# Softmax of two attentions: subtraction and row sums on VectorE, one exponential per 16 heads on ScalarE, and new instruction orders

### Which function is being tuned?

```python
# layer 0 (called A below)
Q, K, V = split(q @ W_q), split(k @ W_k), split(v @ W_v)          # 16 heads of 16
scores = where(mask, einsum('bhqd,bhkd->bhqk', Q, K) / sqrt(16), -1e9)
attn = softmax(scores, axis=-1)                                    # 256 x 77 per head
x = x + tanh(g) * (merge(attn @ V) @ W_o)
x = x + tanh(g) * fp4_linear(silu(fp4_linear(x, w_gate)) * fp4_linear(x, w_up), w_down)
# layer 1 (called B below)
q, k = rope(layer_norm(x) @ Wq + bq), rope(layer_norm(ctx) @ Wk + bk)   # 16 heads of 64
scores = where(valid, einsum('bhqd,bhkd->bhqk', q, k) / sqrt(64), -inf)
attn = softmax(scores, axis=-1)
x = x + tanh(g) * (merge(attn @ v) @ Wo + bo)
x = x + tanh(g) * butterfly_ffn(layer_norm(x))                     # Gelu between two dense matrices
```

### Which lines change?

The maximum stays on VectorE. VectorE then adds the negated maximum, spread over the 77 columns of each head, to the 16 heads in PSUM and writes the result into SBUF, 128 x 1232. From there one ScalarE instruction exponentiates all 1232 columns in place. VectorE sums each head's row, takes the reciprocal and multiplies. The banks of the scores are waited for by the subtraction's semaphore (sub) in place of the exponentials' (p). All four order strings differ. The same edit stands in the pieces a_o and b_o, which wait for sub where they waited for p.

```diff
@@ -573,15 +573,10 @@
                      A[1][0:K, 0:D].rearrange("p (g e n) -> p g e n", g=H // 2, e=2), a.v)
 
-            def scores(s, banks, nm, sm, p_, t):
-                def piece(i):
-                    act.wait_ge(s.max, T * i + t + 1)
-                    for r in range(4):
-                        for n in range(QH):
-                            h = QH * r + n
-                            last = nc.scalar.activation(p_[:, t, h * K:(h + 1) * K], banks[r][:, n * K:(n + 1) * K], ACT.Exp,
-                                                        bias=nm[:, t, h:h + 1], accum_out=sm[:, t, h:h + 1])
-                        last.then_inc(s.p, 1)
+            def scores(s, p_, t):
+                def piece(i):
+                    act.wait_ge(s.sub, T * i + t + 1)
+                    nc.scalar.activation(p_[:, t, :], p_[:, t, :], ACT.Exp).then_inc(s.p, 1)
                 return piece
...
@@ -816,9 +811,9 @@
                         if isinstance(i, int):
                             pe.wait_ge(c_mask, 3)
+                    if t:
+                        pe.wait_ge(a.sub, T * i + 1)
                     for r in range(4):
-                        if t:
-                            pe.wait_ge(a.p, 4 * T * i + r + 1)
                         mm(A[r][:, 0:QH * K], identb[:, :], bc(maskneg[:, t, :], 1, QH), True, False)
...
@@ -830,7 +825,7 @@
                 pe.wait_ge(s.pn, T * i + t + 1)
                 if n < 2:
-                    pe.wait_ge(s.p, 4 * T * i + 5 + n)
+                    pe.wait_ge(s.sub, T * i + T)
                 if n >= 2:
...
@@ -963,9 +958,9 @@
                         pe.wait_ge(b.q, G * j + G)
                         pe.wait_ge(b.len, j + 1)
+                    if t:
+                        pe.wait_ge(b.sub, T * j + 1)
                     for r in range(4):
-                        if t:
-                            pe.wait_ge(b.p, 4 * T * j + r + 1)
                         mm(Bk[r][:, 0:QH * K], onesb[32 * r:32 * r + 1, :], bc(lrow[32 * r:32 * r + 1, :], 1, QH), True, False)
...
@@ -1171,18 +1166,25 @@
                 last.then_inc(done, 1)
 
-            def top(s, ps, nm, t):
-                def piece(i):
+            def top(s, st, ps, nm, p_, t):
+                def piece(i):
+                    st.at(T * i + t)
                     dve.wait_ge(s.s_ps, T * i + t + 1)
-                    V.tensor_reduce(out=nm[:, t, :].rearrange("p (r h) -> p r h", r=4), axis=AX_X, op=ALU.max, negate=True,
-                                    in_=by_head(ps)).then_inc(s.max, 1)
+                    m4 = nm[:, t, :].rearrange("p (r h) -> p r h", r=4)
+                    st.did(V.tensor_reduce(out=m4, axis=AX_X, op=ALU.max, negate=True, in_=by_head(ps)))
+                    st.sync()
+                    V.tensor_tensor(p_[:, t, :].rearrange("p (r h k) -> p r h k", r=4, k=K), by_head(ps), bc(m4, 3, K),
+                                    ALU.add).then_inc(s.sub, 1)
+                    st.end()
                 return piece
 
             def share(s, st, sm, rl, p_, t):
                 def piece(i):
                     st.at(T * i + t)
-                    dve.wait_ge(s.p, 4 * T * i + 4 * t + 4)
+                    dve.wait_ge(s.p, T * i + t + 1)
                     p3 = p_[:, t, :].rearrange("p (h k) -> p h k", k=K)
+                    st.did(V.tensor_reduce(out=sm[:, t, :], in_=p3, axis=AX_X, op=ALU.add))
+                    st.sync()
                     st.did(V.reciprocal(rl[:, t, :], sm[:, t, :]))
...
@@ -1387,20 +1390,20 @@
 
 ORDER_PE = (
-    "a_fT:1 b_pt0:2 a_gu0:1 a_gu1:1 b_pt1:2 b_pt2:2 b_pt3:2 b_o0:2 b_pt4:2 a_gu2:1 b_pt5:2 b_o1:2 b_pt6:2 b_pt7:2 "
-    "a_gu3:1 b_o2:2 a_T:0 b_o3:2 b_y0:2 b_y1:2 a_qkv:0 b_fT:2 a_hT0:1 b_e0:2 a_d0:1 b_e1:2 b_e2:2 a_hT1:1 b_e3:2 "
-    "a_d1:1 a_s0:0 b_c0:2 b_c1:2 b_cT:1 b_T:1 a_s1:0 b_k:1 b_v:1 a_pt0:0 b_q0:1 b_q1:1 b_q2:1 a_pt1:0 b_q3:1 a_o:0 "
-    "b_s0:1 a_y0:0 a_y1:0 b_s1:1 ")
+    "a_gu3:1 b_pt1:2 b_pt2:2 a_T:0 b_pt3:2 b_pt4:2 b_o0:2 b_pt5:2 b_pt6:2 b_o1:2 a_qkv:0 b_pt7:2 b_o2:2 b_o3:2 "
+    "a_hT0:1 b_y0:2 a_d0:1 a_hT1:1 b_y1:2 a_d1:1 a_s0:0 b_fT:2 b_e0:2 a_s1:0 b_e1:2 b_e2:2 b_e3:2 a_pt0:0 a_pt1:0 "
+    "a_o:0 b_cT:1 b_T:1 a_y0:0 a_y1:0 b_c0:2 b_c1:2 b_k:1 a_fT:0 b_v:1 b_q0:1 b_q1:1 b_q2:1 b_q3:1 a_gu0:0 a_gu1:0 "
+    "b_s0:1 a_gu2:0 b_s1:1 b_pt0:1 ")
 ORDER_DVE = (
-    "a_st:0 a_nm:0 b_cst:1 a_gu1:1 a_gu2:1 a_hq0:1 a_gu3:1 b_y0:2 b_y1:2 b_fst:2 b_fnm:2 a_qkv:0 a_hq1:1 a_d0:1 "
-    "b_cnm:1 a_d1:1 b_st:1 a_s0:0 b_nm:1 b_c0:2 b_c1:2 a_n0:0 a_s1:0 b_k:1 a_n1:0 b_v:1 b_q0:1 b_q1:1 b_q2:1 b_q3:1 "
-    "b_s0:1 a_y0:0 a_y1:0 a_fst:0 a_fnm:0 b_s1:1 b_n0:1 b_n1:1 a_gu0:0 ")
+    "a_st:0 a_gu0:1 b_s0:2 a_gu1:1 b_n0:2 b_s1:2 a_gu2:1 b_n1:2 a_nm:0 a_gu3:1 a_hq0:1 a_hq1:1 b_cst:1 b_cnm:1 "
+    "a_qkv:0 a_d0:1 b_y0:2 b_y1:2 b_fst:2 a_d1:1 b_fnm:2 a_s0:0 a_s1:0 a_n0:0 a_n1:0 b_st:1 b_nm:1 a_y0:0 a_y1:0 "
+    "a_fst:0 a_fnm:0 b_c0:2 b_c1:2 b_k:1 b_v:1 b_q0:1 b_q1:1 b_q2:1 b_q3:1 ")
 ORDER_ACT = (
-    "a_s1:1 a_pt0:1 a_pt1:1 a_oT:1 b_s0:2 a_fT:1 b_s1:2 b_pt0:2 a_gu0:1 b_pt1:2 b_pt2:2 b_pt3:2 a_gu1:1 b_pt4:2 "
-    "b_pt5:2 b_oT0:2 b_pt6:2 a_gu2:1 b_pt7:2 b_oT1:2 b_oT2:2 a_T:0 a_gu3:1 b_oT3:2 a_qkv:0 b_fT:2 a_hT0:1 b_e0:2 "
-    "b_e1:2 a_hT1:1 b_e2:2 b_e3:2 a_s0:0 b_cT:1 b_T:1 ")
+    "a_fT:1 a_gu0:1 a_gu1:1 b_s0:2 a_gu2:1 b_s1:2 a_gu3:1 b_pt0:2 b_pt1:2 b_pt2:2 b_pt3:2 b_pt4:2 b_oT0:2 a_T:0 "
+    "b_pt5:2 b_oT1:2 b_pt6:2 a_qkv:0 b_pt7:2 b_oT2:2 a_hT0:1 b_oT3:2 a_hT1:1 b_fT:2 b_e0:2 a_s0:0 b_e1:2 b_e2:2 "
+    "a_s1:0 a_pt0:0 a_pt1:0 b_e3:2 a_oT:0 b_cT:1 b_T:1 ")
 ORDER_POOL = (
-    "a_fst:1 a_st:0 b_fst:2 b_cst:1 b_st:1 ")
+    "b_st:2 a_fst:1 a_st:0 b_cst:1 b_fst:2 ")
 
```

More of the change, by code:

```diff
@@ L88, in __init__ @@
         self.s_ps = sem("a_s_ps")
-        self.max = sem("a_max")
+        self.sub = sem("a_sub")
         self.p = sem("a_p")
@@ L134, in __init__ @@
         self.s_ps = sem("b_s_ps")
-        self.max = sem("b_max")
+        self.sub = sem("b_sub")
         self.p = sem("b_p")
@@ L660, in _ @@
                            "a_oT": a_oT,
-                           **{f"a_s{t}": scores(a, A, nm0, sm0, pa, t) for t in range(T)},
-                           **{f"b_s{t}": scores(b, Bk, nm1, sm1, pbf, t) for t in range(T)},
+                           **{f"a_s{t}": scores(a, pa, t) for t in range(T)},
+                           **{f"b_s{t}": scores(b, pbf, t) for t in range(T)},
                            **{f"a_pt{t}": a_pt(t) for t in range(T)},
@@ L848, in a_o @@
                 pe.wait_ge(a.pt, 8 * i + 8)
-                pe.wait_ge(a.p, 4 * T * i + 4 * T)
+                pe.wait_ge(a.sub, T * i + T)
                 for c in range(C):
@@ L986, in piece @@
                     if g < 2:
-                        pe.wait_ge(b.p, 4 * T * j + 7 + g)
+                        pe.wait_ge(b.sub, T * j + T)
                     if g >= 2:
@@ L1194, in residual @@
                                        op0=ALU.mult, op1=ALU.add).then_inc(done, 1)
-            c_ast, c_anm, c_ashare = chain("a_st", 4), chain("a_nm", 1), chain("a_share", 1)
+            c_ast, c_anm, c_ashare = chain("a_st", 4), chain("a_nm", 1), chain("a_share", 2)
             c_afst, c_afnm, c_agu, c_ahq = chain("a_fst", 4), chain("a_fnm", 11), chain("a_gu", 1), chain("a_hq", 9)
             c_bcst, c_bst, c_bk, c_bq = chain("b_cst", 3), chain("b_st", 4), chain("b_k", 6), chain("b_q", 4)
-            c_bshare, c_bfst = chain("b_share", 1), chain("b_fst", 4)
+            c_atop, c_btop = chain("a_top", 1), chain("b_top", 1)
+            c_bshare, c_bfst = chain("b_share", 2), chain("b_fst", 4)
             def a_st(i):
@@ L1368, in _ @@
                            "b_fst": b_fst, "b_fnm": b_fnm,
-                           **{f"a_s{t}": top(a, psA, nm0, t) for t in both},
-                           **{f"b_s{t}": top(b, psB, nm1, t) for t in both},
+                           **{f"a_s{t}": top(a, c_atop, psA, nm0, pa, t) for t in both},
+                           **{f"b_s{t}": top(b, c_btop, psB, nm1, pbf, t) for t in both},
                            **{f"a_n{t}": share(a, c_ashare, sm0, rl0, pa, t) for t in both},
```

### Where does the old version spend its time?

One profiled execution on the slowest core, in us unless ns is written; L12 is line 12 of the kernel. 1 busy time (PEld: TensorE's weight loads), 2 busy tenths in 40 slices (PEclk: granted clock), 3 DMA queues, 4 the chain that ended last, 5 costly groups with the idle time before them and its releaser, 6 DMA issues.

```text
span 1708.6 us, 27420 instructions
## 1 busy us (share of the span) xinstructions
PE 1464.5 (86%) x9604; PEld 1114.2 (65%) x9604; DVE 1044.8 (61%) x2256; ACT 749.9 (44%) x2923; POOL 95.7 (6%) x120
## 2 busy tenths in 40 slices
PE   4476799898989899898989899898989899898867
PEld 2354567576767667676767767675767667675746
DVE  3576666656575766656675765656576766666441
ACT  1351545454454544454444544454443444454222
POOL 0000000010100000010100000010101000000100
PEclk8697889898989989898989999898989999898968
DMA  9052000000000000000000000000000000000000
GB/s 161 30 83 99 11 1 7 11 6 10 0 16 0 16 0 6 10 6 10 6 10 0 16 0 6 10 6 10 6 10 0 16 0 6 10 8 0 7 1 7
DMA packets 37301, 26.32 MB, mean 15 GB/s; under 512 B 17820, under 2 KB 35532, under 8 KB 37018
## 3 DMA queue, kind: packets, MB, share of 16 engines
q1 hardware_dynamic: 33178, 22.75, 5.7%
q10 hardware_dynamic: 4096, 3.22, 0.6%
HBM read 19.66 MB, written 6.30 MB: 15 GB/s over the span
## 4 chain that ended last, share of the span: by engine, by line
issue 49%; PE 33%; DVE 9%; POOL 4%; ACT 2%; SPq 1%; DMA 0%; POOLq 0%; ACTq 0%; DVEq 0%
PE psB L675 15%; PE psA L675 12%; PE psB L678 4%; PE psA L678 2%; ACT BB L582 1%; POOL XB L462 1%; POOL XB L466 1%; SPq L363 1%; DVE am L1057 1%; DVE AB L1073 1%; DVE AB L1066 1%; DVE xn_a L1077 1%; DVE AB L1075 1%; POOL rs_f L439 1%; POOL rs_g L439 1%
## 5 line engine op out<-in xcount | busy, mean ns | idle before, releaser
L582 ACT ACTIVATE AB<-psA,nm 128x77 f32<-128x77 f32 x512 | 157.5, 360 | 97.1 <-DVE nm L1177 97.1
L582 ACT ACTIVATE BB<-psB,nm 128x77 f32<-128x77 f32 x512 | 157.4, 365 | 85.8 <-DVE nm L1177 85.8
L485 ACT ACTIVATE BB<-psB 128x512 f32<-128x512 f32 (+4 forms) x210 | 117.9, 585 | 142.7 <-PE psB L678 98.4
L485 ACT ACTIVATE AB<-psA 77x512 f32<-77x512 f32 x144 | 78.5, 589 | 155.4 <-PE psA L678 107.7
L582 ACT ACTIVATION_READ_ACCUMULATOR BB<-psB,nm 128x1 f32 x512 | 126.8, 248 | 0.0
L675 PE MATMUL psB<-xT_b,wexp 128*128 128x256 f32 x512 | 124.7, 394 | 1.1 <-ACT xT_b L485 0.7
L582 ACT ACTIVATION_READ_ACCUMULATOR AB<-psA,nm 128x1 f32 x512 | 124.0, 242 | 0.0
L1332 DVE SCALAR_TENSOR_TENSOR BB<-psB,bq,rope 128x256 f32<-128x256 f32 x256 | 106.0, 477 | 24.8 <-PE psB L675 24.8
L678 PE MATMUL psB<-ident,BB 128*77 128x128 f32 x512 | 86.0, 307 | 40.3 <-ACT BB L582 29.3
L1193 DVE SCALAR_TENSOR_TENSOR XB<-psB,tg,XB 128x256 f32<-128x256 f32 x64 | 30.9, 482 | 145.0 <-PE psB L675 145.0
L675 PE MATMUL psB<-wcon,BB 128*128 128x256 f32 x528 | 118.4, 383 | 0.9 <-ACT BB L654 0.9
(11 more groups left out here) (175 smaller groups left out, 2598.8 us busy)
## 6 DMA issues: line engine op xcount, KB each, us to landing
xa<-in_x SPq DMA_DIRECT2D x16, 256.0 KB, 2.8
out<-XB SPq DMA_DIRECT2D x16, 256.0 KB, 2.2
ctx_a<-in_ctx SPq DMA_DIRECT2D x16, 77.0 KB
ctx_b<-in_ctx SPq DMA_DIRECT2D x16, 77.0 KB
scr_up<-early SPq DMA_DIRECT2D x1, 1028.0 KB, 3.9
BB<-scr_up SPq DMA_DIRECT2D x8, 128.5 KB, 6.2
wexp<-in_L_ffn_W_exp ACTq DMA_DIRECT2D x1, 1024.0 KB, 11.1
XB<-in_L_ffn_W_con SPq DMA_DIRECT2D x8, 128.0 KB, 6.3
```

The source lines that it names most:

```text
L485: nc.scalar.activation(dst, src, ACT.Copy).then_inc(s, 1)
L582: last = nc.scalar.activation(p_[:, t, h * K:(h + 1) * K], banks[r][:, n * K:(n + 1) * K], ACT.Exp, bias=nm[:, t, h:h + 1], accum_out=sm[: ...
```

### What were the times without the change?

| | |
|---|---|
| median of three runs | 1707.03 us (1702.59 to 1708.12) |
| the profiled execution, its own time | 1710.41 us |
| its span | 1708.6 us |
| TensorE busy (PE) | 1464.5 us, 86% |
| VectorE busy (DVE) | 1044.8 us, 61% |
| ScalarE busy (ACT) | 749.9 us, 44% |
| GpSimd busy (POOL) | 95.7 us, 6% |
| mean granted TensorE clock | 0.900 of full speed |
| B's maxima on VectorE (L1177, psB) | 32, first at 207.1 us, last at 1652.2 us |
| ScalarE table loads from 800 to 1000 us | 4, 1283 ns each |

### What was expected?

TensorE was taken to set the pace in the steady loop. Per element +0.2 + 2 + 1.2 - 2.5 = +0.9 us of wait, times 16 = +14 us, less some 9 us at start and drain, gave 1712 us, range 1655 to 1750.

### What happened to the run time?

Change in run time: +1.3%.

The changed kernel takes 1726.76 us (median of four runs, 1725.52 to 1732.09) against 1706.91 us before: the ratio is 1.0127 (of the means; the two medians alone give 1.0116), 95% interval 1.0099 to 1.0155. It is slower by 1.3%. The profiled execution has a span of 1723.7 us; the granted clock is 0.909 of full speed, 0.900 before.

A forecast was written before the change was run, and what follows sets the result against it.

The forecast's parts named there:

- ScalarE's relief is mostly off the path: Change takes far less off the path than off ScalarE; score banks held about 2.9 us instead of 6.4.
- The second attention, 5.7 us of wait per element in place of 5.5: TensorE waits 3.7 us before first transposes, 0.5 before second scores, 1.5 before second transposes: 5.7 against 5.5 us.
- The first attention, 2 us of new wait: Six table loads replace two, and four VectorE passes run in a row, delaying its transposes by about 2 us per element.
- Keys and rope, 1.2 us of new wait: Keys and rope stand behind quantisation and residuals on VectorE, adding 1.2 us of TensorE wait per element.
- Small waits hidden, 2.5 us: About 2.5 us per element of small waits, for residuals, rope and normalised rows, go behind other work.
- 9 us saved at start and drain: At start and drain, where shorter softmax chains count in full, some 9 us are saved over the run.
- The busy time taken as unchanged: The forecast summed only TensorE's waits and the start and drain saving, with no term for changed matmul time.
- The strongest way to the other side: Shorter bank hold shrinks the 5.5 us wait to 2, no new waits: 56 us less, 1651 us; chance of faster 0.40.

### Why was the prediction right in its range, and where its sum was wrong?

The prediction was 1712 us, 5 us above the kernel before, with a range of 1655 to 1750 and slower (0.46) slightly ahead of faster (0.40). It added 0.9 us of new wait per element and took 9 us off at start and drain. The time is 1726.8 us, against 1706.9 us before, a ratio of 1.0127 (1.0099 to 1.0155).

- **The main cause.** The change costs more at the first attention than it gives at the second. The new order leaves TensorE 5.45 us of matmuls between the first attention's second scores and its transposes, while each block's softmax takes four VectorE passes of 1.44 us in place of two, and on ScalarE the second block's exponentials stand behind two table loads of 1.28 us and four Gelus. TensorE waits there 2.5 us per element for VectorE's normalisation, where it waited only for copies before (0.7 us), and in three turns of four it falls to half clock on top. Over the run, waits at the first attention's transposes and products rose from 11.7 to 65.0 us and their busy time from 131.8 to 160.8 us. Two things in that chain were taken out, each enough to bring the kernel below the 1707 us of before: with the second block's exponentials ahead of two Gelu pieces on ScalarE, and so one pair of 1.28 us table loads and 1.57 us of Gelus out of the chain, the kernel took 1674.2 us, and those matmuls were busy 137.0 us; without VectorE's row sums in both attentions it took 1648.1 us. Without those of the second attention alone it took 1715.4 us, so it is the first attention that decides.
- **ScalarE's relief is mostly off the path: right.** It is busy 164.9 us less. What reaches TensorE is the shorter hold of the banks, 2.9 us as predicted: the second attention's second scores wait 10.3 us for it over the run, where they had waited 59.5 us. The exponentials' real pace, one in 0.30 us, was the right price of the old chain. The sum had no term for the matmuls behind these waits: the second attention's scores were busy 74.6 us in place of 121.8, as they run together and at the full clock.
- **The second attention, 5.7 us of wait per element in place of 5.5: right in sum (5.8 measured), wrong in its parts.** The first transposes wait 5.3 us and not 3.7. The 1.5 us expected ahead of the second transposes do not show: the gate matmuls between ran at half clock and covered them. With those matmuls moved into the long gap, the second wait appeared (58.5 us over the run) and the time stayed at 1728.2 us. The gap follows from VectorE's chain.
- **The first attention, 2 us of new wait: right cause, too small.** 2.5 us for the normalisation and 0.8 us for copies of transposed weights, where 0.7 us had been. The half clock behind it, 29.0 us over the run, was not in the sum.
- **Keys and rope, 1.2 us of new wait: wrong.** TensorE has no such wait in the loop after; the projections cover VectorE's work on the keys.
- **Small waits hidden, 2.5 us: wrong in net.** About 1.9 us vanished (second layer's normalised rows, rope, quantised rows), but 2.0 us of others came: 0.7 for the transposed rows ahead of the dense layer, 0.7 for the transposed output of the first attention, 0.6 for copies. With the terms above, waits rose by about 3 us per element, from 9 to 12, and not by 0.9.
- **9 us saved at start and drain: wrong.** TensorE's idle time rose by 1.2 us before 180 us, by 7.6 us from 180 to 280 us and by 1.9 us after 1580 us; 2.4 us per 100 us of this is the rise in the loop itself.
- **The busy time taken as unchanged: wrong, and it hid the errors above.** The sum gave TensorE 14 - 9 = 5 us more of idle time; it idles 41.9 us more, but its matmuls take 26.8 us less. Part of this is clock, by an estimate from windows of 1 us 12 us: before, the clock fell in every turn at four waits of 0.8 to 1.0 us and one of 1.95 us within 12 us, for about 14 us; after, in every turn at the one gap of 5.4 us, for 7 to 10 us, and in three turns of four at the first attention. The rest fits the four length-mask matmuls that no longer start one by one. These two kinds of error partly cancelled; that 1712 came within 15 us of 1726.8 is luck.
- **The strongest way to the other side, 1651 us with the wait shrunk and no new ones: did not come.** The second attention's wait did not shrink. The kernel without row sums (1648.1 us), whose output is no softmax, and the one with two ScalarE pieces exchanged (1674.2 us) show that about this much room lay in the waits and the clock behind them.
- **Softmax and order taken apart.** The new softmax with the old orders took 1766.4 us, the old softmax with the new orders 1923.4 us, both slower than the 1726.8 us of the two together. In these runs an order was worth something only with the durations it was made for.

### What carries over to other kernels?

When work moves from an idle engine to a fuller one, count the passes between a result and the matmul that waits for it, not the engine's total: four 1.44 us passes per element were worth 79 us here, while 165 us saved on ScalarE did not make the kernel faster. Before such a change is given up, look at what stands between the links of the new chain on every engine: two pieces exchanged on ScalarE turned 1.3% slower into 2.2% faster. Price a wait of TensorE with what the clock does behind it: in two runs each microsecond of idle time taken away came with 1.0 and 1.4 us less of busy time, and in a third, where the waits that stayed met the half clock more often, with 0.6 us more.

### What did the runs show of the hardware?

**The clock can fall at one and the same waits in one turn and not in the next.** The first attention's matmuls with V (x32) in two turns of the changed kernel, with the same waits of 0.84, 0.78 and 1.68 us ahead in both:

```profile
862.94 3.64 PE L670 MATMUL psA<-AB,v 77*32 77x256 f32 x32 [0.68 <-ACT AB L485]
...
962.74 1.93 PE L670 MATMUL psA<-AB,v 77*32 77x256 f32 x32 [0.68 <-ACT AB L485]
```

Busy time by window (window, length, busy us of TensorE, its weight loads, VectorE, ScalarE and GpSimd, granted clock, DMA share, GB/s) shows the clock at the first of them, 0.50, which is 1.2 of 2.4 GHz:

```profile
862.00:864.00 2.00, 1.32 (x14) 0.60 (x16) 0.00 (x0) 1.72 (x3) 0.00 (x0) 0.50 0.00 0
```

The time at half clock from 400 to 1400 us, from windows of 2 us as 2 x (1 - granted clock) x length, was 150 us before, 139 after, 140 without the second attention's sums, 96 with the exponentials ahead of the Gelus and 75 without all sums. In the last two the first attention's stretches are gone and only those at the long gap are left. The Trainium skill, "TensorE: Matmul & The Clock Gate", section "What's actually happening", says that the throttled state is the default and that activity releases it; the trace agrees, with 5.36 us of wait followed by matmuls at half speed.

**A table load cost its own 1.28 us and no more.** In the changed kernel a Gelu ended at 948.24 us, the load ran from 948.26 to 949.54, and the exponential started at 949.55. The Trainium skill, "ScalarE: Activation LUTs", section "What ACT_TABLE_LOAD costs", gives about 1283 ns for the load and about 1380 ns of drain beside it. The load agrees; no such drain shows here, and the measurement decides. The same page of the Trainium skill, section "Table sets: the hidden batching unit", advises to batch activations by set; the exchange of two pieces on ScalarE did that for one pair of loads, moved 1.57 us of Gelus with it, and took 52.6 us off.

**One exponential with its accumulator read takes 0.30 us, not the 0.6 us of their two durations.** In the kernel before, an exponential starts every 0.30 us, with 0.33 and 0.19 us in the first pair's records and 0.36 and 0.24 us on the mean, so the records overlap and the busy time of such a loop is about twice its real time.
